# First pass of a graph network kernel: six of eight column blocks split in two superchunks, and GpSimd adds up half of the split columns

### Which function is being tuned?

```python
h = jnp.maximum(_layernorm(x, axis=-1), 0.0)
msg = jnp.matmul(adj.T, h)
inv_deg = 1.0 / adj.sum(axis=0)
inv_deg = jnp.where(jnp.isinf(inv_deg), 0.0, inv_deg)
x = x + msg * inv_deg[:, None]
# then: L1 and L2 (normalized adjacency, degrees = row sums of adj), and
# L3: three rounds of v = mlp(adj @ u); u = mlp(adj @ v)
```

### What was edited?

In superchunks 1 and 2 of the first pass six blocks are split instead of four. The split products then run over two PSUM areas, 512 and 256 columns, so each of the three becomes two matmuls. VectorE makes `lo` for 768 columns instead of 512 and adds up the first three split blocks (384 columns); GpSimd adds up the other three, in place, one `tensor_tensor` of 128 x 384 for each piece from the second one on (the first takes the sum of two pieces), and signals `other_added`. Loading a ring buffer again also waits for GpSimd's addition of what it held, and `sum_split` waits for its last one. GpSimd's `inv_root` of the superchunk before stands in its program behind the additions of pieces 13 and 19. The running sums and the turned blocks lie elsewhere. `copy_split` copies 768 columns in two instructions, and six column-sum products and six transposes follow instead of four.

```diff
+WIDE_SPLIT = 6
+OWN_SUMS = 3
+WIDER = (1, 2)
...
+        def split_parts(s):
+            at = s % 2 * 4 * BANK
+            if s == 0:
+                return [(ps[:, 6 * BANK:7 * BANK], 0, BANK)]
+            if s not in WIDER:
+                return [(ps[:, at:at + BANK], 0, BANK)]
+            return [(ps[:, at:at + BANK], 0, BANK), (ps[:, at + BANK:at + BANK + 2 * P], BANK, WIDE_SPLIT * P)]
...
+            to = (h_next[:, TH:TH + SPLIT, :], h_next[:, 2 * TH:2 * TH + WIDE_SPLIT, :],
+                  h_next[:, 4 * TH:4 * TH + WIDE_SPLIT, :],
+                  rows[:, 0, 0:SPLIT, :])[s]
...
+        def other_count(n):
+            return (n // KT - 1) * (KT - 1) + max(n % KT, 1)
...
                     if n >= RING:
                         eng.wait_ge(pieces_used, n - RING + 1)
                         eng.wait_ge(row_summed, n - RING + 1)
+                    if (n - RING) // KT in WIDER:
+                        eng.wait_ge(other_added, other_count(n - RING))
...
-                    piece = ring[:, n % RING, 0:SPLIT_COLS]
+                    width = split_blocks(s) * P
+                    own = (OWN_SUMS if s in WIDER else SPLIT) * P
+                    piece, added = ring[:, n % RING, 0:own], piece_sum(s)[:, 0:own]
                     eng.wait_ge(row_summed, n + 1)
...
                         eng.wait_ge(piece_added, n - MIDWAY)
-                        eng.tensor_tensor(piece_sum(s), piece_sum(s), piece, ALU.add).then_inc(piece_added, 1)
+                        eng.tensor_tensor(added, added, piece, ALU.add).then_inc(piece_added, 1)
                     if n >= MIDWAY + LO:
                         eng.wait_ge(pieces_used, n - LO + 1)
-                    eng.tensor_tensor(lo[:, k % LO, 0:SPLIT_COLS], piece, hi[:, k % HI, 0:SPLIT_COLS].bitcast(F32),
-                                      ALU.subtract).then_inc(sub_ready, 1)
+                    eng.tensor_tensor(lo[:, k % LO, 0:width], ring[:, n % RING, 0:width],
+                                      hi[:, k % HI, 0:width].bitcast(F32), ALU.subtract).then_inc(sub_ready, 1)
...
-            for G in range(SC - 2):
-                for h in range(2):
-                    inv_root(h, norm_turn(G), rstd[:, h, :])
+            def add_other_columns(s, k):
+                n = s * KT + k
+                part = slice(OWN_SUMS * P, WIDE_SPLIT * P)
+                added, piece = piece_sum(s)[:, part], ring[:, n % RING, part]
+                eng.wait_ge(ring_landed[n % RING], 16 * (n // RING + 1))
+                if k == 1:
+                    eng.wait_ge(ring_landed[(n - 1) % RING], 16 * ((n - 1) // RING + 1))
+                    eng.tensor_tensor(added, ring[:, (n - 1) % RING, part], piece, ALU.add).then_inc(other_added, 1)
+                else:
+                    eng.wait_ge(other_added, other_count(n) - 1)
+                    eng.tensor_tensor(added, added, piece, ALU.add).then_inc(other_added, 1)
+
+            for s in WIDER:
+                G = s - 1
+                for k in range(1, KT):
+                    add_other_columns(s, k)
+                    if k == 13:
+                        inv_root(0, norm_turn(G), rstd[:, 0, :])
+                    if k == 19:
+                        inv_root(1, norm_turn(G), rstd[:, 1, :])
...
-                    for j in range(0 if n < MIDWAY else SPLIT, 2 * TH):
+                    for j in range(0 if n < MIDWAY else split_blocks(s), 2 * TH):
...
-                        eng.matmul(split_acc(s), b[:, k, :], hi[:, k % HI, 0:SPLIT_COLS], start=first or n == MIDWAY,
-                                   stop=False, skip_group_check=True)
-                        eng.matmul(split_acc(s), a[:, k, :], hi[:, k % HI, 0:SPLIT_COLS], start=False, stop=False,
-                                   skip_group_check=True)
+                        for w in (b, a):
+                            for summed, c, d in split_parts(s):
+                                eng.matmul(summed, w[:, k, :], hi[:, k % HI, c:d], start=w is b and (first or n == MIDWAY),
+                                           stop=False, skip_group_check=True)
                         eng.wait_ge(sub_ready, n - MIDWAY + 1)
-                        op = eng.matmul(split_acc(s), a[:, k, :], lo[:, k % LO, 0:SPLIT_COLS], start=False, stop=last,
-                                        skip_group_check=True)
+                        for summed, c, d in split_parts(s):
+                            op = eng.matmul(summed, a[:, k, :], lo[:, k % LO, c:d], start=False, stop=last,
+                                            skip_group_check=True)
...
                 eng.wait_ge(piece_added, (s + 1) * KT - MIDWAY)
+                if s in WIDER:
+                    eng.wait_ge(other_added, other_count(s * KT + KT - 1))
```

More of the change, by code:

```diff
@@ L34 @@
 X_BEHIND = (1, 4, 7, 9, 12, 15, 18)
-SPLIT_COLS = SPLIT * P
+WIDE_SPLIT = 6
+OWN_SUMS = 3
+WIDER = (1, 2)
 LN_EPS = 1e-5
@@ L110, in nodes, with split_blocks, strided_sums @@
             return ps[:, at + a:at + b]
[L112 to L123, removed]
+        def split_blocks(s):
+            return WIDE_SPLIT if s in WIDER else SPLIT
+        def strided_sums(s, a, b):
+            at = s % 2 * 4 * BANK
+            return ps[:, at + a * NODE:at + b * NODE].rearrange("p (q f) -> p q f", f=NODE)[:, :, P]
+        def split_parts(s):
+            at = s % 2 * 4 * BANK
+            if s == 0:
[3 more added lines that the diff above has]
+            return [(ps[:, at:at + BANK], 0, BANK), (ps[:, at + BANK:at + BANK + 2 * P], BANK, WIDE_SPLIT * P)]
         def split_turned(s, q):
-            at = (s % 2 * 4 + 1) * BANK
-            return ps[:, at + q * P:at + (q + 1) * P]
+            bank = s % 2 * 4
+            at = (bank + 1) * BANK + q * P if s not in WIDER else                 (bank + 2) * BANK + q * P if q < TH else (bank + 1) * BANK + (q - TH + 2) * P
+            return ps[:, at:at + P]
         def split_sum(s, q):
-            return nodes(s, SPLIT, P + 1 + q, P + 2 + q)
+            return nodes(s, split_blocks(s), P + 1 + q, P + 2 + q)
         def tail(h, q=None):
@@ L138, in piece_sum @@
         def piece_sum(s):
-            to = cols[:, 1, 0:SPLIT, :] if s == SC - 1 else h_next[:, KT // 2 + (s - 1) * TH:KT // 2 + (s - 1) * TH + SPLIT, :]
+            to = (h_next[:, TH:TH + SPLIT, :], h_next[:, 2 * TH:2 * TH + WIDE_SPLIT, :],
+                  h_next[:, 4 * TH:4 * TH + WIDE_SPLIT, :],
+                  rows[:, 0, 0:SPLIT, :])[s]
             return to.rearrange("p q f -> p (q f)")
+        def other_count(n):
+            return (n // KT - 1) * (KT - 1) + max(n % KT, 1)
         x_landed = sems("x_landed", HALVES)
@@ L157, in build @@
         piece_added = sem("piece_added")
+        other_added = sem("other_added")
         split_copied = sem("split_copied")
@@ L455, in copy_split @@
                 eng.wait_ge(pieces_used, (G + 1) * PER)
-                eng.activation(cols[:, 0, 0:SPLIT, :].rearrange("p q f -> p (q f)"), split_acc(s), ACT.Copy)\
-                   .then_inc(split_copied, 1)
+                for summed, a, b in split_parts(s):
+                    op = eng.activation(cols[:, :, :, :].rearrange("p h q f -> p (h q f)")[:, a:b], summed, ACT.Copy)
+                op.then_inc(split_copied, 1)
             def copy_acc(h, G, s):
@@ L751, in add_and_split @@
                         return
-                    piece = ring[:, n % RING, 0:SPLIT_COLS]
+                    width = split_blocks(s) * P
+                    own = (OWN_SUMS if s in WIDER else SPLIT) * P
+                    piece, added = ring[:, n % RING, 0:own], piece_sum(s)[:, 0:own]
                     eng.wait_ge(row_summed, n + 1)
                     if k == 0 or n == MIDWAY:
-                        eng.tensor_scalar(piece_sum(s), piece, 1.0, None, ALU.mult).then_inc(piece_added, 1)
+                        eng.tensor_scalar(added, piece, 1.0, None, ALU.mult).then_inc(piece_added, 1)
                     else:
                         eng.wait_ge(piece_added, n - MIDWAY)
-                        eng.tensor_tensor(piece_sum(s), piece_sum(s), piece, ALU.add).then_inc(piece_added, 1)
+                        eng.tensor_tensor(added, added, piece, ALU.add).then_inc(piece_added, 1)
                     if n >= MIDWAY + LO:
                         eng.wait_ge(pieces_used, n - LO + 1)
-                    eng.tensor_tensor(lo[:, k % LO, 0:SPLIT_COLS], piece, hi[:, k % HI, 0:SPLIT_COLS].bitcast(F32),
-                                      ALU.subtract).then_inc(sub_ready, 1)
+                    eng.tensor_tensor(lo[:, k % LO, 0:width], ring[:, n % RING, 0:width],
+                                      hi[:, k % HI, 0:width].bitcast(F32), ALU.subtract).then_inc(sub_ready, 1)
                 def bulk(k):
@@ L777, in invert_col_sums @@
                 eng.wait_ge(split_summed, s + 1)
-                for half in range(2):
-                    op = eng.reciprocal(inv_raw[:, half, :], node_sums(s, half))
```

(20 more changed lines are left out.)

### Where does the old version spend its time?

One profiled execution on the slowest core, in us unless ns is written; L12 is line 12 of the kernel. 1 busy time (PEld: TensorE's weight loads), 2 busy tenths in 40 slices (PEclk: granted clock), 3 DMA queues, 4 the chain that ended last, 5 costly groups with the idle time before them and its releaser, 6 DMA issues.

```text
span 1565.0 us, 22381 instructions
## 1 busy us (share of the span) xinstructions
PE 1554.3 (99%) x7652; PEld 1307.5 (84%) x7652; DVE 1376.0 (88%) x1714; ACT 1262.9 (81%) x1711; POOL 161.6 (10%) x127
## 2 busy tenths in 40 slices
PE   8999999999999999999999999999999999999999
PEld 8999988888888878888888888888888888888887
DVE  6989899899989999878888889888898888988886
ACT  7868788788888888877878778787787787887775
POOL 2200135131431330000000000000000000000000
PEclk9999999999999999999999999999999999999999
DMA  9999999999999999999999999999999999999993
GB/s 373 391 324 321 319 350 377 352 347 354 346 340 386 355 367 376 373 340 341 332 341 347 349 354 338 357 350 353 349 341 357 355 346 350 345 349 351 374 376 135
DMA packets 156530, 543.15 MB, mean 347 GB/s; under 512 B 17008, under 2 KB 25200, under 8 KB 156416
## 3 DMA queue, kind: packets, MB, share of 16 engines
q1 hardware_dynamic: 152352, 538.90, 94.6%
q10 hardware_dynamic: 3584, 2.23, 0.5%
q0 software_dynamic: 480, 0.59, 0.1%
HBM read 539.56 MB, written 2.10 MB: 346 GB/s over the span
## 4 chain that ended last, share of the span: by engine, by line
PE 96%; DVE 2%; issue 1%; ACT 0%; DMA 0%; POOL 0%; DVEq 0%; ACTq 0%; POOLq 0%
PE ps L1138 25%; PE ps L1131 25%; PE ps L1134 25%; PE ps L1075 8%; PE ps L1218 2%; PE ps L1087 2%; PE ps L1082 2%; DVE lo L768 2%; PE ps L1084 2%; PE ps L1201 1%; PE ps L1199 1%; PE ps L1200 1%; PE ps L1171 0%; PE ps L1191 0%; PE ps L1185 0%
## 5 line engine op out<-in xcount | busy, mean ns | idle before, releaser
L768 DVE TENSOR_TENSOR lo<-ring,hi 128x1024 fp32r<-128x1024 f32 x896 | 1069.3, 1229 | 133.5 <-ACT hi L448 105.1
L448 ACT ACTIVATE hi<-ring 128x1024 fp32r<-128x1024 f32 x896 | 878.7, 1054 | 24.4 <-POOL ring L1003 12.6
L1131 PE MATMUL ps<-hi,h_lo 128*128 128x512 f32 x1784 | 559.9, 395 | 0.2 <-ACT hi L448 0.2
L1138 PE MATMUL ps<-lo,h_hi 128*128 128x512 f32 x1784 | 551.2, 390 | 1.4 <-DVE lo L768 1.1
L1134 PE MATMUL ps<-hi,h_hi 128*128 128x512 f32 x1784 | 550.2, 390 | 0.0
L1138 PEld LDWEIGHTS ps<-lo,h_hi 128*128 128x128 f32 x1784 | 333.6, 188 | 75.4 <-DVE lo L768 6.5
L1134 PEld LDWEIGHTS ps<-hi,h_hi 128*128 128x128 f32 x1784 | 334.9, 188 | 70.5
L1131 PEld LDWEIGHTS ps<-hi,h_lo 128*128 128x128 f32 x1784 | 329.7, 188 | 68.2 <-issue 4.1
L546 ACT ACTIVATE rows<-ps,mb 128x512 f32<-128x512 f32 x114 | 78.6, 690 | 114.0 <-PE ps L1201 55.0
L1075 PEld LDWEIGHTS ps<-h,ring 128*128 128x128 f32 x1152 | 147.5, 194 | 15.6 <-issue 6.2
L1075 PE MATMUL ps<-h,ring 128*128 128x129 f32 x1152 | 148.7, 277 | 6.3 <-ACT h L391 6.3
(11 more groups left out here) (119 smaller groups left out, 738.1 us busy)
## 6 DMA issues: line engine op xcount, KB each, us to landing
ring<-in_adj_t SPq DMA_DIRECT2D x896, 512.0 KB, 5.4
ring<-in_adj SPq DMA_DIRECT2D x127, 512.0 KB, 5.5
xs<-in_x SPq DMA_DIRECT2D x7, 256.0 KB, 10.4
out<-xs ACTq DMA_DIRECT2D x6, 256.0 KB, 7.1
ring<-in_adj ACTq DMA_DIRECT2D x1, 512.0 KB, 3.7
out<-xs SPq DMA_DIRECT2D x1, 256.0 KB, 2.2
xs<-in_x SPq DMA_DIRECT2D x1, 192.0 KB, 3.9
mw<-in_L_gnn_uv_W POOLq DMA_DIRECT2D x3, 64.0 KB, 4.9
```

The source lines that it names most:

```text
L448: eng.activation(hi[:, k % HI, :], piece_source(k, G), ACT.Copy).then_inc(hi_ready, 1)
L768: eng.tensor_tensor(lo[:, k % LO, :], piece_source(k, G), hi[:, k % HI, :].bitcast(F32), ALU.subtract).then_inc(lo_ready, 1)
L1131: eng.matmul(acc(s % 2, h), b[:, k, :], hi[:, k % HI, h * BANK:(h + 1) * BANK], start=first, stop=False)
L1138: op = eng.matmul(acc(s % 2, h), a[:, k, :], lo[:, k % LO, h * BANK:(h + 1) * BANK], start=False, stop=last)
```

### What were the times without the change?

| | |
|---|---|
| time, median of three | 1567.4 us |
| the profiled execution's own time | 1566.8 us |
| its span in the trace | 1565.0 us |
| TensorE (PE) busy | 1554.3 us, 99% |
| VectorE (DVE) busy | 1376.0 us, 88% |
| ScalarE (ACT) busy | 1262.9 us, 81% |
| GpSimd (POOL) busy | 161.6 us, 10% |
| TensorE's granted clock | 1.0 of full |
| second superchunk, 60 to 114 us: PE, DVE, ACT, POOL busy | 54.0, 47.6, 38.2, 2.9 us |
| third superchunk, 114 to 166 us: PE, DVE, ACT, POOL busy | 52.0, 45.3, 38.2, 2.8 us |

### What did the forecast say?

The prediction took VectorE and GpSimd, excluding each other, as the bound: 2.14 us a piece against 1.59. 34 us for 62 additions plus some 6 us for inverse roots made about 40 us slower: 1607 us, range 1580 to 1640.

### What happened to the run time?

The kernel now needs 2.4% more time.

The changed kernel takes 1605.03 us (median of 5; 1604.14 to 1606.87) against 1566.99 us: a ratio of 1.0244, 95% interval 1.0233 to 1.0255, so 38 us slower.

A forecast was written before the change was run, and what follows sets the result against it.

The forecast's parts named there:

- TensorE's saving: Superchunks two and three: half the fp32 records go, split products widen; saves nothing to 0.1 us a piece, at most 6 us.
- VectorE's own two passes at 1.34 us a piece: VectorE in the changed superchunks: 384 columns cost some 0.47 us and 768 some 0.87, which fits alone against 1.59 us.
- The evidence for the exclusion: A 128-column GpSimd addition lasted 7.20 us beside eight back-to-back VectorE subtractions, so the two seem to exclude each other.
- The price of an addition: GpSimd's new 384-column addition: between 0.454 and 1.36 us, taken as 0.8, added to VectorE's 1.34 us a piece.
- The path: Ring slots and column sums wait for GpSimd's additions, so the lag of 0.55 us an addition lies on the path.
- The sum: Whole kernel: 34 us from 62 additions and some 6 us from waits for inverse roots, about 40 us slower.
- 34 us for the additions: Changed superchunks: VectorE plus GpSimd need 2.14 us a piece against 1.59, so 62 additions times 0.55 us.
- 6 us for inverse roots: VectorE waits some 6 us more for inverse roots, which now stand behind GpSimd's additions.
- The rival: GpSimd fits between VectorE's instructions without holding it, TensorE keeps the pace: 64 times 0.06 us saved, 1563.5 us; faster: 0.07.

### Why was the prediction right in direction and size, and which steps were off?

**The main cause.** A GpSimd addition of 128x384 and a VectorE instruction with two inputs in SBUF exclude each other, for 0.82 us an addition. VectorE had 96.7 us of work in the 100.2 us that the two superchunks take without these additions, so there was hardly any idle time to take the additions. With them VectorE was busy 140.6 of 141.8 us: 29 subtractions, 21 running-sum additions and six other instructions were lengthened, 56 for GpSimd's 62 additions. Leaving out only the additions and the waits for them brought the kernel from 1605.0 to 1563.2 us; putting only the additions onto the old four-block split brought it from 1567.1 to 1598.4 us; replacing each by an instruction of similar length that moves four columns gave 1565.0 to 1565.9 us at full clock (median of all ten runs 1569.1, six of them at a clock of 0.998 or 0.999). The Trainium skill, "SBUF — State Buffer", section "Who interferes with whom", states that a VectorE instruction with two SBUF inputs contends with a GpSimd instruction that reads SBUF, and, in section "Terms", that the loser blocks fully. The trace agrees: the 768-column subtraction took 0.94 us alone and 1.76 us behind an addition, a fixed 0.82 us more.

**TensorE's saving: right.** The prediction put it between nothing and 0.1 us a piece. Without GpSimd's additions the pieces were 1.51 us apart instead of 1.59, so 0.08 us. Over 64 pieces that is 5 us, and 3.9 us were left. Two column-sum products and two transposes more at the end of each superchunk probably took back the rest.

**VectorE's own two passes at 1.34 us a piece: right.** In the timeline of the kernel without the additions they start again every 1.34 us.

**The evidence for the exclusion: half of it.** The prediction read it from one row of the kernel before, a GpSimd addition of 128 columns that lasted 7.20 us while VectorE ran subtractions back to back, against 0.454 us at best. That row shows GpSimd kept waiting, while VectorE, with a subtraction every 1.145 us, paid nothing. That VectorE can pay as well stood a little later in the same trace, and the prediction did not use it:

```profile
264.29 10.74 POOL L1003 TENSOR_TENSOR ring<-ring,ident 128x128 f32<-128x128 f32 x6 [6.63 <-DMA ring<-in_adj_t]
274.63 1.48 DVE L768 TENSOR_TENSOR lo<-ring,hi 128x1024 fp32r<-128x1024 f32 x1
276.83 1.20 DVE L768 TENSOR_TENSOR lo<-ring,hi 128x1024 fp32r<-128x1024 f32 x1
```

The first subtraction met the last of six additions of 128 columns and took 0.28 us more than the second, which met none. In the whole kernel before, 30 of 896 such subtractions took 1.35 to 1.54 us, each with an addition beside it. Three times 0.28 is 0.84 us, an estimate for 384 columns.

**The price of an addition: right by luck.** The prediction took 0.8 us, a pick between 0.454 and 1.36 us, as the addition's own duration. That duration measured 1.02 us at the least and 1.36 us on average. What belongs in the sum is the time that VectorE loses to an addition, and that measured 0.82.

**The path: wrong.** The prediction put the lag on the path because ring buffers wait for GpSimd and the column sums wait for its last addition. Neither held the kernel: ScalarE waited 0.4 us for a piece to land, and GpSimd's last addition ended at 193.0 us, 15.6 us before the column-sum products at 208.6. The path ran through VectorE's own lengthened instructions, and TensorE waited 31.5 us for the `lo` that they make.

**The sum: near, by terms that cancel.** The prediction had 34 us for the additions and 6 us for inverse roots that now stand behind them, 40 in all; measured were 38. The 6 us, for which the prediction gave no source, did not occur: VectorE's waits were 0.5 us in all, none of them for an inverse root. Only ScalarE waited for what follows the inverse roots (36.5 us, off the path). On the other side the prediction left out VectorE's tail work, statistics and message additions: 96.7 busy us less 64 times 1.34 makes 11 us. Third, 62 times 0.8 is 50 us, but VectorE's busy time grew by 43.9 us over the run without additions: some additions ran beside instructions that did not get longer, such as the message addition, which reads PSUM and SBUF (337 ns on average with the additions, 342 without). So VectorE was busy for 86 + 11 + 44 = 141 us, of the 141.8 that the two superchunks took.

**The rival: wrong.** That GpSimd fits between VectorE's instructions without holding it, 1563.5 us, is what the time would be if the additions cost nothing: 1563.2 us were measured with none. VectorE was idle for only 3.4 us there in both superchunks, so there were hardly any gaps to fit into.

**What the change was worth by its parts.** The wider split with VectorE adding up everything took 1582.8 us: VectorE's extra 384 columns cost 19.6 us over the kernel in which nobody adds them up, GpSimd's additions of the same columns 41.8 us. Work moved to GpSimd cost VectorE more than doing it itself.

### What carries over to other kernels?

Before moving elementwise work to an idle GpSimd, look in the trace for a GpSimd instruction beside a busy VectorE. A wide spread of its durations for one shape (0.45 to 8.1 us here) says that VectorE keeps it waiting. Whether VectorE pays as well shows in VectorE's own durations: 1.48 instead of 1.20 us in the kernel before, with no wait shown before it. In the chain of waits that lengthening can stand under "issue". Where both signs show, both loads must be added on one timeline. Splitting a stage wider pays only while the engine that makes the split, here VectorE, has room for it together with its tail work.

### What was not expected of the hardware?

GpSimd's additions went one with each VectorE instruction once they ran, but the first one did not get in at all while VectorE ran back to back. The timeline of the changed kernel around it, GpSimd alone and then VectorE alone:

```profile
54.89 14.39 POOL L1020 TENSOR_TENSOR h_next<-ring 128x384 f32<-128x384 f32 x1 [7.52 <-DMA ring<-in_adj]
69.42 11.53 POOL L1023 TENSOR_TENSOR h_next<-h_next,ring 128x384 f32<-128x384 f32 x8
```

```profile
67.47 0.94 DVE L781 TENSOR_TENSOR lo<-ring,hi 128x768 fp32r<-128x768 f32 x1
68.86 0.18 DVE L800 RECIPROCAL inv_raw<-ps 128x4 f32<-128x4 f32 x1 [0.46 <-PE ps L1202]
...
69.56 0.91 DVE L812 TENSOR_TENSOR inv_deg<-inv_fin,inv_cap 128x8 f32<-128x8 f32 x1
```

It stood for 14.39 us and ended at 69.28, 0.87 us after the subtraction that ended at 68.41 and left VectorE idle. The next instruction of VectorE with two SBUF inputs that met an addition was one of 8 columns, and it took 0.91 us instead of 0.17. The Trainium skill, "SBUF — State Buffer", section "Summary: rules for kernel authors", has the second to issue wait until the first finishes; here it waited over more than twenty VectorE instructions, and the measurement decides. Why GpSimd then took turns with VectorE, from 69.42 us on, was not tried.

The kernel with a power of 128x4 in the place of each addition shows that being kept waiting and costing time are two things:

```profile
55.05 9.90 POOL L1021 TENSOR_TENSOR h_next<-spare,minus_half 128x4 f32<-128x4 f32 x1 [8.05 <-DMA ring<-in_adj]
64.72 0.56 DVE L780 TENSOR_TENSOR h_next<-h_next,ring 128x384 f32<-128x384 f32 x1 [0.66 <-ACT hi L454]
```

The first power, four columns wide, also stood until 0.9 us after VectorE fell idle, yet no subtraction of VectorE was lengthened in that kernel.

Small instructions paid the same price: the shift of 128x4, 0.15 us before, took 0.96 us on average. A `tensor_scalar` copy of 128x384 with one tensor input took 0.35 us at best and 1.17 us in the midst of the additions, so it was held as well.
